# Routing as side work of the first attention step, one-hots of steps 1 and 2

**Profile.** How to read it: one execution, slowest core, us unless ns; L and a number is a source line. 1 busy time by engine, 2 the same in 40 slices (tenths; PEclk the granted TensorE clock), 3 DMA queues, 4 the chain that set the end, 5 groups by cost and what they waited for, 6 DMA issues and landing times.

```text
span 500.8 us, 8266 instructions
## 1 busy us (share of the span) xinstructions
PE 397.4 (79%) x2964; PEld 215.7 (43%) x2964; DVE 300.1 (60%) x779; ACT 165.0 (33%) x387; POOL 167.9 (34%) x155
## 2 busy tenths in 40 slices
PE   2749555797793989388989899789978899988867
PEld 2548222454342434234744345437434445643324
DVE  6874989665753595047475676453555564467455
ACT  3325300231342425223152524142424453332500
POOL 6311614303622164203628184521011101293640
PEclk9956958757987899769999999899998999999789
DMA  8458892279329933998186878893997591474721
GB/s 267 156 164 194 296 383 78 80 118 286 98 82 163 273 77 85 160 295 219 51 190 165 245 192 188 216 274 106 139 239 182 154 157 17 127 243 115 243 84 44
DMA packets 57352, 85.72 MB, mean 171 GB/s; under 512 B 3840, under 2 KB 44640, under 8 KB 55776
## 3 DMA queue, kind: packets, MB, share of 16 engines
q1 hardware_dynamic: 49040, 71.24, 55.7%
q10 hardware_dynamic: 5200, 9.77, 5.3%
q0 software_dynamic: 3072, 4.20, 5.1%
HBM read 62.84 MB, written 22.15 MB: 170 GB/s over the span
## 4 chain that ended last, share of the span: by engine, by line
PE 49%; DVE 26%; DMA 10%; POOL 4%; issue 4%; SPq 3%; ACT 2%; ACTq 1%; DVEq 0%; POOLq 0%
PE ring L1137 7%; PE ring L1061 6%; PE pmax L939 6%; PE pv L975 6%; PE psc L955 5%; DVE mx L833 4%; PE ring L1042 4%; DMA k<-parts_d 4%; PE ring L1104 4%; DVE wdn L788 4%; PE ring L1122 2%; DMA parts_d<-parts 2%; PE pmax L941 2%; DVE rots L818 2%; DMA acc<-in_L_attn_x 2%
## 5 line engine op out<-in xcount | busy, mean ns | idle before, releaser
L833 DVE TENSOR_REDUCE mx<-pmax 128x1 f32<-128x384 f32 (+3 forms) x176 | 108.4, 640 | 71.4 <-PE pmax L941 68.7
L677 ACT ACTIVATE probs<-psc 128x512 f32<-128x512 f32 (+1 forms) x176 | 93.9, 558 | 111.5 <-PE psc L957 108.8
L939 PE MATMUL pmax<-k,q 96*128 96x128 bf16 (+3 forms) x256 | 74.0, 327 | 45.0 <-DVE mx L833 23.7
L955 PE MATMUL psc<-q,k 99*128 99x512 bf16 (+3 forms) x256 | 69.8, 317 | 8.7 <-ACT probs L677 6.7
L939 PEld LDWEIGHTS pmax<-k,q 96*128 96x128 bf16 x256 | 26.4, 104 | 90.1 <-DVE mx L833 39.1
L542 POOL DMA_INDIRECT exp_mem<-xn_rows,toku x16 | 16.0, 1000 | 114.1 <-ACT exp_mem L683 82.1
L588 POOL DMA_INDIRECT y_planes<-exp_mem,sctu x16 | 25.6, 1598 | 84.0 <-ACT exp_mem L704 50.7
L941 PE MATMUL pmax<-cstb,identb 128*128 128x128 bf16 x256 | 53.6, 236 | 0.0
L975 PE MATMUL pv<-probs,att_mem 128*32 128x128 f32 (+3 forms) x512 | 51.8, 479 | 0.0
L957 PE MATMUL psc<-cstb,identb 128*128 128x128 bf16 x256 | 51.5, 228 | 0.0
L955 PEld LDWEIGHTS psc<-q,k 99*128 99x128 bf16 x256 | 25.7, 102 | 40.6 <-ACT probs L677 21.2
(11 more groups left out here) (163 smaller groups left out, 598.0 us busy)
## 6 DMA issues: line engine op xcount, KB each, us to landing
wgu_mem<-in_L_ffn_w_gate SPq DMA_DIRECT2D x16, 704.0 KB, 10.0
wgu_mem<-in_L_ffn_w_up SPq DMA_DIRECT2D x16, 704.0 KB, 12.4
wdn<-in_L_ffn_w_down SPq DMA_DIRECT2D x16, 704.0 KB
y_planes<-den ACTq DMA_DIRECT2D x4, 2304.0 KB, 17.7
parts_d<-parts SPq DMA_DIRECT2D x48, 128.0 KB
q<-parts_d SPq DMA_DIRECT2D x48, 128.0 KB, 5.3
wdn<-y_planes SPq DMA_DIRECT2D x8, 512.0 KB, 4.4
wgu_mem<-y_planes SPq DMA_DIRECT2D x8, 512.0 KB, 6.3
```

Source lines behind the costliest of these rows:

```text
L677: nc.scalar.activation(probs[:, o:o + n * w], psc[(NF * g + i) % 2][:, 0:n * w], ACT.Exp, scale=DK ** -0.5).then_inc(exp_done, 1)
L833: nc.vector.tensor_reduce(mx[:, qc, h0:h0 + n], r, AX.X, ALU.max).then_inc(max_emptied, 1)
L939: nc.tensor.matmul(o, q6[0:KQ, u % 2, h, P * qc:P * qc + P], k6[0:KQ, u % 2, h, 0:w], start=True, stop=False)
L955: nc.tensor.matmul(o, k6[0:KM, u % 2, h, P * kc:P * kc + P], q6[0:KM, u % 2, h, P * kc:S], start=True, stop=False)
```

**Old kernel.**

| what | before |
| --- | --- |
| median of three runs | 499.62 us |
| profiled execution, its own time | 502.75 us |
| its span in the trace | 500.8 us |
| TensorE busy | 397.4 us (79%) |
| VectorE busy | 300.1 us (60%) |
| ScalarE busy | 165.0 us (33%) |
| GpSimd busy | 167.9 us (34%) |
| mean granted TensorE clock | 0.891 of full speed |
| last copy of logits begins (L628) | 43.74 us |
| one-hot comparisons (L788), 128 in four sets | 22.8 us, sets of 4.4 to 8.3 us |
| maxima of a step's 11 tiles (L833), 176 in 16 steps | 108.4 us |
| y_planes<-den, zeros, four issues | 2,304 KB each |

**Task.**

```python
xn = layernorm(x)                          # x: [4, 512, 256] f32, 2048 tokens
# attention: 16 heads of 16, rotary, causal
q, k, v = heads(xn @ wq.T), heads(xn @ wk.T), heads(xn @ wv.T)
q, k = rope(q), rope(k)
attn = softmax(where(causal, q @ k.T / 4, -inf)) @ v
attn = merge(attn) @ wo.T
# experts: 64 of them, top 6, capacity 32, 176 inner
topk_w, topk_i = top_k(softmax(xn @ gate_w.T), 6)
pos = rank of the token among those of its expert, in order of tokens
slots with pos < 32: y = (silu(x_slot @ w_gate[e]) * (x_slot @ w_up[e])) @ w_down[e]
moe = sum over a token's slots of topk_w * y
shared = (silu(xn @ sw_gate) * (xn @ sw_up)) @ sw_down
out = x + attn + moe + shared
```

**Change tried.** Attention step 0 follows the logits at once. Routing (`route`, now in two halves), `cum` (now on GpSimd), `pos` and `weights` hang in step 0 as side work, with the first values and shared products; the one-hots move to steps 1 and 2, the zeros too, and the gather of slots stands at the end of step 2, for step 1. Experts begin four places later. The write of q and k parts is a stage of its own (`parts`), projections go at places 3 and 7 of every second step, the q and k loads at the start of the step behind. The writes of `xn` rows (`rows`) are spread over the start.

```diff
--- before.py
+++ after.py
@@ -93,17 +93,14 @@
 
 START = [
     ('ln', 0), ('wT', 0), ('wT', 1), ('wT', 2), ('wT', 3), ('wT', 4), ('xT', 2), ('ln', 1), ('xT', 0),
-    ('xT', 1), ('xT', 3), ('proj', (0, 0)), ('proj', (0, 1)), ('ln', 2), ('xT', 4), ('lg', 0), ('xT', 5),
+    ('xT', 1), ('xT', 3), ('proj', (0, 0)), ('proj', (0, 1)), ('rows', 0), ('rows', 1), ('parts', 0), ('ln', 2), ('xT', 4), ('lg', 0), ('xT', 5),
     ('lg', 3), ('lg', 1), ('xT', 7), ('xT', 6), ('lg', 2), ('ln', 3), ('lg', 4), ('xT', 8), ('xT', 9),
-    ('lg', 5), ('xT', 10), ('lg', 6), ('xT', 11), ('lg', 7), ('xT', 12), ('lg', 8), ('xT', 13), ('lg', 9),
+    ('lg', 5), ('xT', 10), ('lg', 6), ('qk', 0), ('rows', 2), ('rows', 3), ('xT', 11), ('lg', 7), ('xT', 12), ('lg', 8), ('xT', 13), ('lg', 9),
     ('xT', 14), ('lg', 10), ('xT', 15), ('lg', 11), ('lg', 12), ('lg', 13), ('lg', 14), ('lg', 15),
-    ('route', 0), ('qk', 0), ('V', (0, 0)), ('V', (0, 1)), ('weights', 0), ('sh', (0, 0, 0)),
-    ('sh', (0, 0, 1)), ('pos', 0), ('pos', 1),
 ]
 
-QK_AT = [
-    (1, 18), (3, 2), (5, 2), (7, 0), (9, 0), (11, 3), (13, 6),
-]
+QK_AT = [(2 * u - 1, 0) for u in range(1, NU)]
+PARTS_AT = [(0, 19)] + [(2 * u - 2, 17) for u in range(2, NU)]
 
 
 def at(n):
@@ -111,33 +108,28 @@
     return n // 16, n % 16
 
 
-EXPERTS_AT = [[at(49 + n * 23 // 2 + d) for d in (0, 4, 8, 12, 15)] for n in range(NG)]
+EXPERTS_AT = [[at(53 + n * 23 // 2 + d) for d in (0, 4, 8, 12, 15)] for n in range(NG)]
 PLANES_AT = [at(240 + 2 * c) if c >= 8 else (14, 19) for c in range(NC)]
 TREE_AT = [at(242 + 2 * c) for c in range(NC)]
 COMB_AT = [at(244 + 2 * c) for c in range(NC)]
 
-ONEHOT_AT = [
-    (0, 7), (0, 15), (1, 7), (1, 15),
-]
-
-ONEHOT_USE_AT = [
-    (0, 16), (1, 6), (1, 10), (1, 18),
-]
+ROUTE_AT, CUM_AT, POS_AT, WEIGHTS_AT = [(0, 0), (0, 5)], [(0, 7)], [(0, 14), (0, 14)], [(0, 16)]
+ONEHOT_AT = [(1, 2), (1, 10), (2, 2), (2, 10)]
+ONEHOT_USE_AT = [(1, 6), (1, 15), (2, 6), (2, 16)]
+FIRST_V_AT = [(0, 9), (0, 12)]
+FIRST_SHARED_AT = [(0, 1), (0, 5)]
 
 V_AT = [
     (5, 13), (5, 19), (9, 16), (9, 17), (13, 17), (13, 18),
 ]
 
 SHARED_AT = [
-    (0, 19), (0, 19), (1, 17), (1, 17), (7, 17), (7, 17), (8, 17), (9, 1), (9, 19), (10, 2), (11, 16),
+    (1, 8), (1, 8), (1, 17), (1, 17), (7, 17), (7, 17), (8, 17), (9, 1), (9, 19), (10, 2), (11, 16),
     (12, 1), (12, 17), (12, 17), (13, 15), (13, 15), (15, 7), (15, 13), (15, 15), (16, 1), (16, 19),
     (17, 0),
 ]
 
-PROJ_AT = [
-    (0, 15), (0, 17), (2, 6), (2, 11), (4, 13), (4, 15), (6, 15), (6, 16), (7, 16), (7, 17), (8, 16),
-    (8, 17), (9, 13), (9, 16),
-]
+PROJ_AT = [(0, 8), (0, 13)] + [(2 * u - 2, e) for u in range(2, NU) for e in (3, 7)]
 
 FIN_AT = [
     (6, 17), (6, 19), (6, 19), (7, 1), (10, 16), (10, 16), (10, 19), (11, 0), (14, 18), (14, 18), (14, 19),
@@ -158,9 +150,14 @@
 
     put("take", TAKE_AT)
     put("tden", TDEN_AT)
-    put("zero", [(0, 2), (0, 6), (0, 10), (0, 14)])
+    put("route", ROUTE_AT)
+    put("cum", CUM_AT)
+    put("pos", POS_AT)
+    put("weights", WEIGHTS_AT)
+    put("zero", [(1, 1), (1, 8), (2, 1), (2, 8)])
     put("planes", PLANES_AT)
     put("tree", TREE_AT)
+    put("parts", PARTS_AT, range(1, NU))
     put("qk", QK_AT, range(1, NU))
     for u, positions in enumerate(NORM_AT):
         put("norm", positions, [(u, q) for q in range(NORMS[u])])
@@ -169,10 +166,10 @@
         for kind, at in zip(("xg", "gu", "aT", "dn", "sc"), positions):
             put(kind, [at], [n])
     put("oh", ONEHOT_USE_AT)
-    put("V", V_AT, [(b, i) for b in range(1, B) for i in range(2)])
+    put("V", FIRST_V_AT + V_AT, [(b, i) for b in range(B) for i in range(2)])
     put("proj", PROJ_AT, [(u, i) for u in range(1, NU) for i in range(2)])
     put("hot", ONEHOT_AT)
-    put("sh", SHARED_AT, [(b, m, i) for b in range(B) for m in range(3) for i in range(2)][2:])
+    put("sh", FIRST_SHARED_AT + SHARED_AT, [(b, m, i) for b in range(B) for m in range(3) for i in range(2)])
     put("fin", FIN_AT)
     for s in range(NA + 2):
         for e in range(16):
@@ -184,7 +181,7 @@
             out += side.pop((s, place), [])
             if place == 16 and s < NA:
                 out.append(("mT", s))
-        if s == 1:
+        if s == 2:
             out += [("disp", 0), ("slots", 0), ("wperm", 0), ("sct", 0)]
     assert not side, side
     out += [("store", c) for c in range(NC - CB, NC)]
@@ -473,16 +470,13 @@
                              ).then_inc(wdn_in[buf], 16)
 
             for kind, a in SCHED:
-                if kind == "lg" and a == NC - 1:
-                    for b in range(B):
-                        sp.wait_ge(xn_ready, CB * (b + 1))
-                        sp.dma_start(xn_v[b], xn[:, CB * b:CB * b + CB, :]).then_inc(xn_out, 16)
+                if kind == "rows":
+                    sp.wait_ge(xn_ready, CB * (a + 1))
+                    sp.dma_start(xn_v[a], xn[:, CB * a:CB * a + CB, :]).then_inc(xn_out, 16)
                 elif kind == "slots":
                     load_experts(0)
                     load_experts(1)
-                elif kind == "proj" and a[1] == 1:
-
-                    a = a[0]
+                elif kind == "parts":
                     buf = a % 2
                     sp.wait_ge(parts_ready, split_count(a))
                     if a >= 2:
@@ -551,6 +545,13 @@
                     if u >= 1 and i == 0:
                         pool.wait_ge(parts_out, 6 * 16 * u)
                     split(nc.gpsimd, link, i)
+                elif kind == "cum":
+                    pool.wait_ge(pool_set, 5)
+                    pool.wait_ge(mask_ready, 1)
+                    for c in range(1, NC):
+                        nc.gpsimd.tensor_tensor(cum[:, c, :], cum[:, c - 1, :], mask[:, c - 1, :], ALU.add
+                                                ).then_inc(cum_ready, 1)
+                        pool.wait_ge(cum_ready, c)
                 elif kind == "weights":
 
                     pool.wait_ge(rsum_ready, 1)
@@ -629,7 +630,7 @@
                 elif kind == "qk" and a == 0:
                     act.wait_ge(c_in, 16)
                     nc.scalar.activation(cstb[:, :], cst[:, C_TRI:C_END], ACT.Copy).then_inc(const_b, 1)
-                elif kind == "route":
+                elif kind == "route" and a == 0:
                     act.wait_ge(negtop_ready, 1)
                     emptied(act, ("lg", NC - 1))
                     for c in range(NC):
@@ -755,16 +756,12 @@
                         last = nc.vector.max(top8[:, c, :], L[:, c, :])
                     link(last)
                     nc.vector.tensor_scalar(negtop[:, :], top8[:, :, 2], -1.0, None, ALU.mult).then_inc(negtop_ready, 1)
+                elif kind == "route":
                     for c in range(NC):
                         last = nc.vector.match_replace(Lrep[:, c, :], top8[:, c, :], L[:, c, :], -BIG)
                     link(last)
                     nc.vector.tensor_tensor(mask[:, :, :], L[:, :, 0:E], Lrep[:, :, 0:E], ALU.is_gt
                                             ).then_inc(mask_ready, 1)
-                    dve.wait_ge(mask_ready, 1)
-                    for c in range(1, NC):
-                        nc.vector.tensor_tensor(cum[:, c, :], cum[:, c - 1, :], mask[:, c - 1, :], ALU.add
-                                                ).then_inc(cum_ready, 1)
-                        dve.wait_ge(cum_ready, c)
                 elif kind == "pos":
                     if a == 0:
                         dve.wait_ge(ex_ready, NC)
@@ -868,6 +865,8 @@
                         continue
                     if b >= 1 and m == 0:
                         emptied(dve, ("fin", CB * b - 1))
+                    elif m == 0:
+                        dve.wait_ge(xn_out, 16 * (B + 1))
                     r = filled(dve, (kind, a))
                     nc.vector.scalar_tensor_tensor(hT[0:mw, m, :], gsh[0:mw, :], 0.5, r[0:mw, :],
                                                    ALU.mult, ALU.mult).then_inc(dve_emptied, 1)
```

**Effect.** Slower: a run takes 7.2% more time than it did.

The changed kernel took 536.28 us, the median of four runs (534.84 to 538.56). The kernel before, run beside it, took 499.62 us (498.3 to 503.43). The ratio is 1.0717, with a 95% interval of 1.0658 to 1.0776: slower by 7%, or 36.7 us, where 488 us had been forecast. The profiled execution of the changed kernel took 537.05 us, its span is 535.2 us.

A forecast was written before the change was run, and what follows sets the result against it. VectorE was taken to bound most of the rebuilt stretch, about 44 to 134 us, with the work behind TensorE-bound. The sum was 499.6 - 12 (step 2 ending earlier) + 1 (later experts), about 488 us, range 481 to 498.

The forecast's parts named there:

- The work behind is the same in sum, so only about 1 us is returned.: Behind attention step 2: same work in sum, TensorE-bound; experts four places later may return 1 us of the gain.
- The steps of the forecast for attention steps 0 to 2: Attention steps 0 to 2: step 0 ends near 68 us, step 2 near 122 us, 12 us earlier than before.
- Attention starts 12 to 14 us earlier.: Start of attention: first maximum near 45 to 47 us instead of 58.87, no longer behind routing.
- Step 0 lasts 22 us.: Attention step 0, with routing, maxima, rotations and shared products mixed in: lasts 22 us, ends near 68 us rather than 75.
- counted as 3.4 us saved: Chain of additions moved from VectorE to GpSimd: 3.4 us, the only VectorE work saved.
- Step 1 takes 25 us, step 2 29.: Step 1 loses a one-hot set and a rotation, 25 us for 32; step 2 gains a set of 4.4 to 8 us, 29 for 27.
- The strongest way to the other side: the zeros hold ScalarE's queue and the rows that steps 1 and 2 wait for, 503 us.: Steps 1 and 2: 9 MB of zeros delay awaited rows, TensorE waits behind routing; 15 us lost; slower by over 1%: 0.07.

**Why the prediction was wrong.**

**The main cause.** The change moved the one-hots and the gather of slots a whole attention step later, from the end of step 1 to the end of step 2, but the first expert by only four of 16 places, and the loads of q and k for unit 2 hardly at all (two places forward, to the start of step 3). The expert buffers share memory with the routing tables and the one-hots, so the first six expert loads (704 KB each) can't go out before the one-hots are used. Before, these loads had been issued by 117 us, and the q and k loads went out at 149 us with nothing of theirs in front. After, they filled the queue at 148 to 159 us and the q and k loads came behind them: the last k load landed 20.85 us after its issue instead of 9.41, and TensorE stood 13.78 us at the head of step 4 instead of 8.07. Steps 3 and 4 together lost 15.4 us, the largest part of the 34.4 that the profiled executions differ by; 12.0 were lost in steps 0 to 2 and 7.0 behind step 4.

Four runs bear on it. With the gather back at the end of step 1 and the experts back in their old places, the changed kernel's steps 3 and 4 took 42.9 us (60.4 in the change, 45.0 before), though the time was still 528.89 us, as the packed one-hots made step 1 longer by 13 us. Moving one-hots, gather, zeros and experts late in the kernel before, with nothing else of the change, took 542.85 us against 502.15, as much as the whole change; in its profiled execution half of the loss (22.8 us) stands in steps 3 and 4. Giving the changed kernel room there, with the q and k loads ahead of the expert loads and the experts starting twelve places later, took 510.95 us: 25 of the 37 us back. Of these, 15 came in steps 3 and 4. The other 10 came behind step 4, where the experts now stand later and closer together; no run tells what that alone is worth, and this run also took away the wait of 8.07 us that the kernel before had. With the loads' order alone it took 528.2, because then the first expert waited for its weights (14.68 us on VectorE) inside TensorE's ordered list. Both waits had to go.

The Trainium skill, page "DMA: Bandwidth & Descriptors", section "Queues, rings and completion order", says that each DMA engine consumes the descriptors of a queue in ring order. The trace agrees: the same k load lands 20.85 us after issue behind the experts' loads, and its three pieces land 9.3, 10.6 and 12.2 us after issue when they go out ahead of those (in the kernel with room behind the gather).

**"The work behind is the same in sum, so only about 1 us is returned."** This step failed. The sum of work was right (2,964 matmul instructions on TensorE in both, VectorE 299.0 us busy for 300.1). But the profiled spans differ by 12.0 us at the end of step 2 and by 34.4 at the end: 22.4 us arose behind it, 9.4 of them in step 4 alone. So this step missed by 21 us and gave most of the loss. The steps of the forecast for attention steps 0 to 2, judged next, missed by 24 together: their end was to come 12 us earlier and came 12.0 later. A sum of busy time says nothing about the distance between a load's issue and its use. The rows that would have told were there: the SyncE queue of the kernel before, its expert loads and their landing times, and a wait of TensorE of 8.07 us for k that already stood at the head of step 4 in the kernel before (at 162.22 us). With a wait there already, whatever delays that load lengthens it.

**"Attention starts 12 to 14 us earlier."** It did start 9.8 us earlier (49.06 us for 58.87), held by the k load, which landed at 47.9. It did not help: step 0 ended 6.1 us later instead of 7 us earlier.

**"Step 0 lasts 22 us."** It lasted 33.2 (49.06 to 82.27). VectorE's work had been summed about right, 23.4 of the 33 us between 49 and 82; the idle 10 us were missed. Of these, 5.95 us are one wait: VectorE's list has a shared product at place (0, 1), its tanh stands on ScalarE behind the 16 exponentials of the routing (5.4 us), and everything behind in VectorE's list waits along. The running sum `cum`, counted as 3.4 us saved, took 6.0 us on GpSimd for 3.36 on VectorE. VectorE isn't seen to wait for it, and no run shows that it cost anything. With routing put back ahead of attention the changed kernel took 528.3 us. So mixing routing into step 0, which was to bring the gain, cost 8 us. In the profiled executions only 1.2 us of it show in step 0 itself; 4.6 show in step 1, where the first one-hot set runs beside GpSimd's work on the weights.

**"Step 1 takes 25 us, step 2 29."** They took 31.6 and 36.6. Step 2 took 36 to 37 us in every run that has two one-hot sets in it, that of the kernel before with only the late part of the change included (36.3). The step got both of its sets new (4.42 and 7.05 us), where one had been counted; the set that had run at its border with step 1 left it. So VectorE had 5.1 us more to do in it (24.4 for 19.3), and the step grew by 5.9. The forecast had let the added work fill VectorE's idle time; it did not: 11.4 us were idle before, 12.1 after. The first set was mis-sized too. It was to take 8.3 us at worst; it took 10.06 us beside GpSimd's work on the weights, and step 1 kept its length, 31.6 us. The Trainium skill, page "GPSIMD Engine Reference", section "Architecture", says that GpSimd's memory ports are shared with VectorE. The traces agree with that: the same 32 comparisons took 4.4 us alone, and 10.06 and 13.24 us beside GpSimd's elementwise work; with routing put back ahead of attention, which leaves GpSimd idle beside the first set, that set took 4.42 us. No run removed GpSimd's work alone, so the share of the port in it is not shown.

**"The strongest way to the other side: the zeros hold ScalarE's queue and the rows that steps 1 and 2 wait for, 503 us."** It named the right kind of cause, transfers in front of loads that are waited for, but the wrong transfers. With the zeros in step 0 the changed kernel took 533.8 us, with an interval that overlaps its own.

**What stays open.** The kernel with room behind the gather is still 1.6% above the kernel before. Its span is 11.8 us behind at the end of step 2 (150.3 for 138.5) and 9.6 at the end, so this rest arises in steps 0 to 2. The wait for tanh, the slow one-hot set and the mixing in step 2 are seen there, but no run took each away alone. The 7.0 us that the change loses behind step 4 have no cause shown either; with the gather back at the end of step 1, 6.5 of them stayed. Nor is it settled why the late part alone, in the kernel before, cost as much as the full change: in its profiled execution (549.0 us) 22.9 us arose behind step 6, where the changed kernel loses 4.4, with waits of TensorE of 7.36 us at 386.8 us and 5.11 us at 436.2 us for the transfer of row maxima (q<-mrow).

**What to carry to other kernels.**

When a stage moves, list what its end releases, loads above all, and move its users by as much: here 4.2 MB of loads went out 37 us later (from 148 us for 111), while their first user moved by four places and the loads behind them hardly at all. Look at what else waits in the same queue behind them, and whether a wait is there already. And filling an idle engine by mixing needs its in-order neighbours to be ready: one operation that waits 6 us in the list costs as much as it costs all that stand behind it.

**What the runs showed of the hardware that was not expected.**

A set of 32 one-hot comparisons (128x256 bf16) on VectorE took 4.42 us with GpSimd idle, 7.05 us with GpSimd's 128x512 elementwise work beside its first half, and 10.06 and 13.24 us with GpSimd's 128x1024 elementwise work beside it. The chain of 15 additions on 128x64 bf16 took 3.36 us on VectorE, 6.00 us on GpSimd.
